# Dropping tied probabilities in a top-p mask: one reversed replacement over the row, or one per half

## What was changed

In each group of the second step, the ties of a row are dropped by one `match_replace` over all 2048 columns read backwards, with up to `EX` copies of `V_`. The count of ties in the upper half (`MH`), the difference (`DH`) and the second tile of values are gone.

```diff
-        (T_, TB, F_, GE, Q_, FH, V_, SM, LO, HI, THETA, EX, EM, MH, DH) = range(15)
+        (T_, TB, F_, GE, Q_, FH, V_, SM, LO, HI, THETA, EX, EM) = range(13)
...
-        eq8 = sb("eq8", [P, 2, G, 8])
+        eq8 = sb("eq8", [P, G, 8])
...
                             v = op(nc.vector.scalar_tensor_tensor(
                                 out=tv[:, s, 0:R8], in0=top[:, s, 0:R8], scalar=S1(V_, s), in1=cum[:, s, 0:R8],
                                 op0=ALU.is_equal, op1=ALU.mult, accum_out=S1(EX, s)))
-                        for s in range(G):
-                            w = op(nc.vector.tensor_scalar(cand2[:, s, 0:64], cg[:, s, 64:128], S1(V_, s), None,
-                                                           ALU.is_equal, ALU.add, accum_out=S1(MH, s)))
                         since(v)
-                        e = [op(nc.vector.tensor_scalar(eq8[:, 1, s, :], iota8[:, :], S1(EX, s), S1(V_, s), ALU.is_lt,
-                                                        ALU.mult)) for s in range(G)]
-                        since(w)
-                        v = op(nc.vector.tensor_tensor(S(DH), S(EX), S(MH), ALU.subtract))
-                        since(v)
-                        f = [op(nc.vector.tensor_scalar(eq8[:, 0, s, :], iota8[:, :], S1(DH, s), S1(V_, s), ALU.is_lt,
+                        e = [op(nc.vector.tensor_scalar(eq8[:, s, :], iota8[:, :], S1(EX, s), S1(V_, s), ALU.is_lt,
                                                         ALU.mult)) for s in range(G)]
                         for s in range(G):
                             since(e[s])
-                            op(nc.vector.match_replace(mk[:, s, :N // 2 - 1:-1], eq8[:, 1, s, :],
-                                                       prob[:, b, s, :N // 2 - 1:-1], 0.0))
-                            since(f[s])
-                            e[s] = op(nc.vector.match_replace(mk[:, s, N // 2 - 1::-1], eq8[:, 0, s, :],
-                                                              prob[:, b, s, N // 2 - 1::-1], 0.0))
+                            e[s] = op(nc.vector.match_replace(mk[:, s, ::-1], eq8[:, s, :], prob[:, b, s, ::-1], 0.0))
```

## The program it belongs to

```python
def _top_p_attention(X, W1, W2, W3):
    q = X @ W1.T @ W2.T
    k = X @ W3.T
    probs = jax.nn.softmax(q @ k.T / TAU, axis=-1)
    idx = jnp.argsort(-probs, axis=-1)
    sp = jnp.take_along_axis(probs, idx, axis=-1)
    cs = jnp.cumsum(sp, axis=-1)
    keep_sorted = cs - sp < TOP_P                     # 0.9
    rows = jnp.arange(probs.shape[0])[:, None]
    mask = jnp.zeros(probs.shape, dtype=bool).at[rows, idx].set(keep_sorted)
    A = probs * mask
    return A / jnp.maximum(A.sum(-1, keepdims=True), 1e-12)

for n in range(2):
    A = _top_p_attention(Xa, W1, W2, W3)
    Xf = R @ Xf
    Xa = A @ Xa
    Z = Z + Xf @ U1[n].T + Xa @ U2[n].T
```

## Baseline

| | us |
|---|---|
| median of 3 runs | 878.03 (876.16 to 878.96) |
| the profiled execution's own time | 878.68 |
| its span | 876.9 |
| TensorE (PE) busy | 747.0 (85%) |
| VectorE (DVE) busy | 661.9 (75%) |
| ScalarE (ACT) busy | 483.1 (55%) |
| GpSimd (POOL) busy | 273.4 (31%) |
| VectorE in the chain that ended last | 33% of the span |

### Its profile

How to read it: one execution, slowest core, us unless ns; L and a number is a source line. 1 busy time by engine, 2 the same in 40 slices (tenths; PEclk the granted TensorE clock), 3 DMA queues, 4 the chain that set the end, 5 groups by cost and what they waited for, 6 DMA issues and landing times.

```text
span 876.9 us, 15803 instructions
## 1 busy us (share of the span) xinstructions
PE 747.0 (85%) x5226; PEld 537.2 (61%) x5226; DVE 661.9 (75%) x2280; ACT 483.1 (55%) x724; POOL 273.4 (31%) x584
## 2 busy tenths in 40 slices
PE   4999999759898878899999989677777797888894
PEld 2555555428887734577777769474454775876563
DVE  6668677733344266989984399999899999999757
ACT  4967686214444414646646277477696775922153
POOL 3401330354665500121110024040422576770000
PEclk9999999789999979999999999797998987989997
DMA  8684000056767430000000000000000000202001
GB/s 154 99 129 67 22 20 7 26 172 177 210 191 208 126 96 1 1 1 1 1 1 1 1 1 3 1 1 1 1 1 1 2 1 14 84 2 32 1 1 48
DMA packets 47368, 41.95 MB, mean 48 GB/s; under 512 B 7376, under 2 KB 44112, under 8 KB 47280
## 3 DMA queue, kind: packets, MB, share of 16 engines
q1 hardware_dynamic: 29488, 19.95, 8.2%
q0 software_dynamic: 11456, 14.62, 8.1%
q10 hardware_dynamic: 6336, 6.32, 2.6%
HBM read 39.69 MB, written 9.57 MB: 56 GB/s over the span
## 4 chain that ended last, share of the span: by engine, by line
DVE 33%; PE 19%; ACT 5%; issue 4%; POOLq 1%; DVEq 0%; POOL 0%; ACTq 0%
DVE big L1616 6%; PE bank L2159 5%; PE bank L2063 4%; DVE cand L1534 4%; PE bank L2142 3%; DVE rm L1374 3%; DVE hacc L1529 3%; DVE cand L1380 2%; DVE big L1605 2%; DVE cand L1555 2%; DVE big L1602 2%; DVE top L1550 2%; PE bank L2343 2%; ACT big L1889 1%; PE bank L2356 1%
## 5 line engine op out<-in xcount | busy, mean ns | idle before, releaser
L2142 PE MATMUL bank<-ident,big 128*128 128x128 f32 x512 | 81.1, 307 | 28.4 <-DVEq L1639 18.6
L1889 ACT ACTIVATE big<-bank 128x512 f32<-128x512 f32 x128 | 70.9, 597 | 49.8 <-PE bank L2142 49.1
L2142 PEld LDWEIGHTS bank<-ident,big 128*128 128x128 f32 x512 | 62.0, 155 | 55.9 <-ACT big L1889 20.8
L2063 PE MATMUL bank<-kk,qq 64*128 64x512 f32 x256 | 76.2, 712 | 16.9 <-ACT big L1859 16.3
L1859 ACT ACTIVATE big<-bank,negm 128x2048 f32<-128x2048 f32 x32 | 62.7, 1958 | 47.1 <-DVE fsc L1666 36.7
L2070 PEld LDWEIGHTS bank<-parts,adjT 128*128 128x128 bf16 x1536 | 86.6, 98 | 2.9 <-issue 2.1
L2070 PE MATMUL bank<-parts,adjT 128*128 128x128 bf16 x1536 | 87.9, 219 | 0.5 <-DVE xn L1459 0.5
L1616 DVE SCALAR_TENSOR_TENSOR big<-big,st 128x2048 f32<-128x2048 f32 x32 | 73.9, 2347 | 3.4 <-PE bank L2142 3.3
L403 POOL DMA_INDIRECT ys_scratch<-big,parts x62 | 59.9, 967 | 46.4 <-ACT big L770 31.2
L860 PE MATMUL bank<-big,xn 128*128 128x512 f32 x128 | 62.2, 608 | 4.8 <-DVE big L554 4.8
L652 DVE TENSOR_TENSOR big<-big,bank 128x512 f32<-128x512 f32 x31 | 21.3, 687 | 57.4 <-ACT big L788 34.2
(11 more groups left out here) (382 smaller groups left out, 1555.4 us busy)
## 6 DMA issues: line engine op xcount, KB each, us to landing
big<-in_L_ffn_w_dram SPq DMA_DIRECT2D x93, 128.0 KB
big<-in_adj_dram POOLq DMA_DIRECT2D x8, 512.0 KB, 8.4
big<-xs_scratch ACTq DMA_DIRECT2D x31, 132.0 KB
kk<-in_adj_dram POOLq DMA_DIRECT2D x4, 512.0 KB, 8.4
qq<-in_adj_dram POOLq DMA_DIRECT2D x4, 512.0 KB, 10.1
xs_scratch<-hacc SPq DMA_DIRECT2D x9, 132.0 KB
xs_scratch<-hacc ACTq DMA_DIRECT2D x8, 132.0 KB
res<-in_x_dram SPq DMA_DIRECT2D x4, 256.0 KB, 6.5
```

The costliest lines, as they stand in the source:

```text
L1889: nc.scalar.activation(MT[:, 4 * q:4 * q + 4, s * P:(s + 1) * P], bank[:, 5 + q % 2, :].rearrange("p (j i) -> p j i", j=4), ACT.Copy).then ...
L2063: nc.tensor.matmul(bank[:, c, :], qq[lo:lo + DA, (g * G + s) * P:(g * G + s + 1) * P], kk[lo:lo + DA, c * CH:(c + 1) * CH], start=True, st ...
L2142: mm = nc.tensor.transpose(bank[:, 5 + q % 2, j * P:(j + 1) * P], mk[:, s, jt * P:(jt + 1) * P], ident[:, :])
```

## Forecast, written ahead of the run

VectorE was taken to bound the kernel where the change acts. At 1.13 us per group, 6.8 us from groups 2 to 7 and half to all of 2.26 us from groups 0 and 1 took 878.0 to 870.0 us, range 867.3 to 873.5.

## On the chip

Change in run time: +94.2%.

The changed kernel takes 1707.04 us in the median of 10 runs (1703.2 to 1709.19), the kernel before 878.5 us beside it (876.16 to 882.35). The ratio is 1.9425, with a 95% interval from 1.939 to 1.9459. The profiled execution's span is 1706.8 us, with a mean granted clock of TensorE of 0.723 of full speed (0.936 in the kernel before).

What follows compares the result with a forecast made beforehand.

Steps and rivals of the forecast that it cites:

- The step that failed: Second top-p step, each group: four replacements of 1024 elements become two of 2048, with the elements touched staying the same.
- two fixed costs: Replacements per group: 4.78 us for four becomes 4.52 us for two, so 0.26 us goes.
- a slower rate over 2048 elements: Reversed replacement costs 3.0 us each, 6.0 us where 4.78 stood; adds 0.35 us per group, about 881 us; slower: 0.03.
- The sum for the removed work: Per group of two row tiles: 0.87 us of small work plus 0.26 us of replacements, 1.13 us in all.
- an allowance of 0.10 us for latency: Estimated bare latency ahead of the remaining small tiles, since the removed counts used to cover the wait for the tie number.
- Some 8 us: Whole gain from 878.0 us: 6.8 us from groups 2 to 7, plus half to all of 2.26 us from groups 0 and 1.
- the chain that ended last: Second top-p step: this chain runs through the replacements in all eight groups, with no VectorE idle time ahead of them.
- nearly pure VectorE time: Groups 2 to 7: VectorE busy 34.58 of 35.00 us between 710 and 745; they should give 6.8 us in all.
- The mild rival: VectorE, freed, meets the next group's probabilities later than now and waits: 874 to 876 us; no separate chance given.
- The part behind the step: The tail after about 803 us, forecast to be unchanged.

## Afterwards

### Why the prediction was wrong

The prediction was 870 us, with a range of 867.3 to 873.5 us and a chance of 0.91 for faster and 0.03 for slower; the kernel took 1707.04 us where 878.5 us stood before, 1.94 times as long.

- **The step that failed: that one replacement over the row does the same work as the two over halves.** The prediction said that the elements touched stay the same and only two fixed costs are saved. It costed the replacement by its length and never by what it can do. `match_replace` takes eight values, and each replaces one element; two half rows have sixteen places, a whole row has eight. Counted in the reference's float32 arithmetic, four of the 2048 rows have 9 or 10 copies of the smallest kept value to lose, in groups 2, 4 and 7 of the eight groups of 256 rows. There the changed kernel keeps a tie or two too many, the kernel's own test of the kept sum flags the row, and the flag starts a 40-step bisection that finds the cut anew, over both tiles of the group, with all other engines idle.

- **The main cause, measured.** In the changed kernel's trace three bisections last 283.6, 274.3 and 274.3 us, 832.2 us in all, against 829.9 us by which the span grew; the trace of the kernel before has none. With the old half-row replacements but at most eight ties dropped in all, the kernel took 1710.05 us, with bisections in the same three groups. With a second whole-row replacement, so sixteen places at full width, it took 912.54 us with no bisection. With seven places, a fourth group joined, the one whose fullest row has eight ties, and it took 1984.59 us. With the bisection left out, the changed kernel took 877.50 us. The kernel before took 882.43 us beside these four. So it is the number of places, and not the width.

- **The rivals that were named were both about time.** The dearest was a slower rate over 2048 elements, at 3.0 us each and about 881 us in all; the rate held, at 2274 ns against 1208 ns for half the length. A change of what the operation can do had no price in the sum, although the code shows a branch to the bisection behind it. That branch is not among the costs of the page before, because it wasn't taken once.

- **The sum for the removed work was right in its size per group.** Forecast were 1.13 us in each of eight groups. From the read-out of the last tie count `EX` to the mask pass, the last group of the kernel before took 790.99 to 797.13, 6.14 us; group 4 of the changed kernel took 969.63 to 974.66, 5.03 us: 1.11 us less. The sum held an allowance of 0.10 us for latency that no row gave; the gap there measured 0.11 us (969.63 to 969.74).

- **What of it reaches the end was set too high, and the chain was misread.** Some 8 us were to go. With the bisection left out, 4.9 us went by the medians and 5.5 us by the estimated ratio (3.5 to 7.3 us). The prediction said that the chain that ended last runs through the replacements in all eight groups. It runs through them in seven; in group 2 it goes through TensorE and ScalarE from 593.17 to 629.35 us, up to the sum of the flags that VectorE reads at a group's end, and VectorE waited 2.77 us for it. Without the bisection, groups 0, 1 and 4 to 7 saved 7.18 us and groups 2 and 3 together lost 1.08 us, by one trace of each kernel. The prediction had called groups 2 to 7 nearly pure VectorE time, from a stretch at 710 to 745 us; groups 2 and 3 lie earlier, and there TensorE is close behind. In group 3 its flag sum came 4.48 us later, counted from the end of group 2, with its granted clock at 0.82 in the mean of the group where it had been 0.95, and VectorE waited 3.97 us where it hadn't waited. Why the clock was lower there stays open.

- **The mild rival named another wait.** It let VectorE, freed, wait for the probabilities of the next group, which would leave 874 to 876 us. The waits that grew were for TensorE's flag sum, from 2.77 to 5.21 us over groups 2 and 3, and VectorE came to the read of group 3 only 0.37 us earlier. So a gain short of the forecast, as that rival had it, is no proof of its mechanism. The part behind the step took 0.97 us more in the same trace, where it was called unchanged.

### What to carry to other kernels

When two operations are merged into one, compare what each can do (places, copies, outputs), and not only its length: the row count and the width can match while a capacity is halved. Then look for a branch behind it, and ask which values take it: a path that isn't in the trace before has no price there, and four rows of 2048 were enough for 832 us. The time saved on a busy engine should be checked group by group against the next engine it hands over to; the stretch with the highest share speaks only for itself.

### What the runs showed of the hardware

Each value given to the replacement takes out one element and no more. If it took out every equal element, rows with even one tie to drop would lose the ties that have to stay, the check for too small a kept sum would start the bisection in all eight groups (31 to 44 of 256 rows have such ties in each), and none of the runs shows that; and with seven places in place of eight just the group with a row of eight ties was added. The Trainium skill, "Vector Engine (DVE) Microarchitecture Reference", section 3.9 on the match hardware, says that exactly eight values are loaded, one per slice. The runs agree as far as they go: without the eighth place a fourth group started the bisection (1984.59 against 1707.04 us), and with a second pass of eight no group did (912.54 us). The same section says that any streamed element equal to one of these values is replaced. The runs decide against it: one copy per value is.

A reversed replacement read the whole row at the rate of the half: 2274 ns for 2048 elements and 1208 ns for 1024, 1.04 ns per element, and in place on its own output it took the same 2273 ns.
